# Attention on one core: row maxima from half differences, exponentials of two banks at once, values in 65 columns, and projections in score places

## The chip, the core and the metric

The kernel runs on one core of one Trainium2 chip. A core has a matrix engine (TensorE, PE in the rows; PEld is its loading of weights), a vector engine (VectorE, DVE), a scalar engine with table functions (ScalarE, ACT), a general one (GpSimd, POOL), and SyncE (SP), which here issues DMAs. TensorE writes into the eight banks of PSUM, each 512 fp32 columns wide. Each engine works through its own list of instructions in the order in which it is written; engines wait for each other through semaphores. The metric is the device time of one execution in microseconds.

## What is computed

```python
def reference(x, ctx, lenS2, ...):
    x = x + xattn(layernorm(x), ctx, ctx, lenS2, ...)  # 16 heads of 64, width 256
    x = x + ffn(layernorm(x), ...)                     # best 2 of 8 experts, 512 hidden
    return x

def xattn(query, key, value, lengths, ...):
    q = rope(layer_norm(query) @ Wq + bq)              # 2048 queries, by heads
    k = rope(layer_norm(key) @ Wk + bk)                # 1601 keys
    v = layer_norm(value) @ Wv + bv
    scores = einsum('bhqd,bhkd->bhqk', q, k) / sqrt(64)
    scores = where(arange(1601) < lengths, scores, -inf)
    return einsum('bhqk,bhkd->bhqd', softmax(scores), v) @ Wo + bo
```

The change touches `xattn` alone. The number of valid keys is an input: a list of instructions is written for each of 10 to 13 key tiles of 128, and the chip chooses one. In the runs shown it is the one for 10 tiles, 1280 keys.

## The kernel before

**Numbers in halves.** Operands of matmuls are bf16. Where more is needed, a number is a high and a low half: `XH`, `XL` the normalised inputs, `CHI`, `CLO` the normalised context, `w_hi`, `w_lo` the weights, `Q1`, `Q2`, `K1`, `K2` the queries and keys of a head (`K1` holds the high half over the low half, `K2` the high half and a row of ones that takes the row maximum, kept as a row of `Q2`, from the scores). `VV` holds the low half, the high half and a column of ones, 129 columns.

**Stages.** Preparation (normalising, rope tables, transposes) ends before 57.5 us in the profiled execution, attention follows until 1019 us, then come the output projection and the experts, which the change leaves as they are. Attention goes by head pairs: a loop over seven pairs, and the last pair written out behind it, without projections of a next one. A pair has eight *blocks* (two heads, four groups of 512 queries); a block has five *slots* m = 0 to 4 of two key tiles each.

**A slot.** TensorE writes scores for two key tiles into the banks `sc0` and `sc1` (lines 570 and 571, two matmuls of 512 columns for each); ScalarE takes one exponential of 512 columns for each tile into `prob` (708). The low half of `prob` is made by VectorE in slots m = 0, 2, 4 (812) and by GpSimd in m = 1, 3 (887); the high half is read in place. Two slots later (`LAG`) TensorE multiplies with the values (`times_v`): for each of eight query quarters of 128 a matmul of 129 columns (609) and one of 65 (611), summed in `pv`, which has two banks. After the block ScalarE copies `pv` out, VectorE inverts the sums (817), GpSimd adds the two halves and multiplies (899, 902), and SyncE stores.

**The maximum.** The maximum over keys that softmax takes away is found beforehand from rough scores of high and low halves, one block ahead. A *part* is 128 queries by 427 keys (583, into one of three banks `mx`), and VectorE reduces each (800) to a column of `part_max`; a block has twelve parts, spread over the slots. `max_column` (806) joins them, `max_row` turns them with four small matmuls into a row in slot m = 3, and ScalarE copies it, negated, into `Q2` (720): once in a block. In slot m = 3 TensorE does `max_row` first, then scores, then parts; in the others the first part, scores, the other parts.

**Projections.** While a pair is worked on, the next pair's projections are made in eleven *units*: four of queries (512 columns), four of keys (320), three of values (four, four and two key tiles), each into the one bank `pj` (552, 557). What belongs to unit k is hooked to slot `hook_slot(k)` of the 40 in a pair, on every engine: ScalarE empties `pj` (674), SyncE swaps rows by DMA for rope, VectorE multiplies with cosines, GpSimd with sines (876), VectorE adds (`turn`), ScalarE takes the high half (683), GpSimd the low half (881), and SyncE loads the finished `Q`, `K` and `VV` of the next pair (`load_q`, `load_k`, `load_v`; 963 is one of the key load). Keys past the valid ones are replaced by the first key in `turn`. `need(engine, semaphore, ...)` is a wait for a count.

The code that the diff touches:

## Time and profile before

| | |
|---|---|
| times of three runs | 1374.50, 1378.71, 1379.44 us; median 1378.71 |
| the profiled execution | 1380.57 us, span 1378.7 us |
| mean granted clock of TensorE | 0.916 |
| attention | about 107 to 1019 us |

A profile shows one execution. The span goes from its first to its last instruction. Rows give an engine's busy time, the number of instructions in an `x`, and for what ended an engine's idle time the engine and the tile after `<-`. The granted clock is 1.00 at TensorE's full speed and near 0.5 at its lower level.

### The profile page before, as it was taken

The page shows a single profiled execution, that of the slowest core. Times are in us where ns is not written, and L with a number is a line of the kernel's source. Part 1 is how long each engine was busy: PE and PEld are TensorE (multiplying, and loading weights), DVE is VectorE, ACT ScalarE, POOL GpSimd, SP SyncE. Part 2 cuts the span into 40 slices and gives each one's busy share as a digit, 9 for nine tenths or more (in the row PEclk, how much of TensorE's full clock was granted, in tenths as well). Part 3 has the DMA queues.
Part 4 walks back from the last instruction along what each step waited for, and adds up shares of the span by engine and source line. Part 5 has one row for each costly group of instructions (what it writes and reads, how often), then busy time and mean ns, then how long its engine had stood idle before and what let it go on. Part 6 is the DMA issues. An engine that isn't in the chain of part 4 may idle for free. (4 is left out here: it accounts for less than half of the span.)

```text
span 1378.7 us, 31670 instructions
## 1 busy us (share of the span) xinstructions
PE 1100.5 (80%) x10244; PEld 722.2 (52%) x10407; DVE 1056.8 (77%) x1791; ACT 651.0 (47%) x1196; POOL 696.3 (51%) x496
## 2 busy tenths in 40 slices
PE   1648888889879888887988888899958842999992
PEld 0324555556546555555655555566647741666661
DVE  6647998999899799889979989999937761444444
ACT  3524555555555554555555555456636530223230
POOL 0063754765575486457448547755537647000046
PEclk9667999999999999999999999999979965999997
DMA  7043122321412412151141214212038704211134
GB/s 246 16 103 100 36 56 65 101 50 37 131 36 55 125 42 54 29 137 44 40 130 44 57 51 114 51 31 65 13 104 319 252 17 133 70 53 53 53 97 141
DMA packets 99015, 115.58 MB, mean 84 GB/s; under 512 B 45197, under 2 KB 79054, under 8 KB 98638
## 3 DMA queue, kind: packets, MB, share of 16 engines
q1 hardware_dynamic: 88270, 86.92, 23.4%
q10 hardware_dynamic: 7552, 18.51, 4.1%
q0 software_dynamic: 3072, 8.39, 2.0%
q8 instruction: 94, 1.54, 0.5%
q14 instruction: 27, 0.22, 0.1%
HBM read 43.61 MB, written 30.80 MB: 54 GB/s over the span
## 5 line engine op out<-in xcount | busy, mean ns | idle before, releaser
L800 DVE TENSOR_REDUCE part_max<-mx 128x1 f32<-128x427 f32 x768 | 419.5, 592 | 75.0 <-PE mx L583 74.1
L708 ACT ACTIVATE prob<-sc 128x512 f32<-128x512 f32 x640 | 349.4, 595 | 230.5 <-PE sc L571 227.1
L887 POOL TENSOR_TENSOR prob_lo<-prob 128x1024 bf16<-128x1024 f32 x128 | 251.5, 1965 | 270.5 <-ACT prob L708 270.5
L583 PE MATMUL mx<-K,Q 128*128 128x427 bf16 x768 | 244.2, 360 | 85.2 <-DVE part_max L800 55.2
L609 PE MATMUL pv<-VV,prob 128*128 128x129 bf16 x2560 | 276.0, 224 | 1.8 <-POOL prob_lo L887 1.6
L611 PE MATMUL pv<-VV,prob_lo 128*128 128x65 bf16 x2560 | 266.8, 196 | 0.0
L571 PE MATMUL sc<-Q,K 65*128 65x512 bf16 x640 | 252.6, 395 | 9.5 <-issue 4.4
L812 DVE TENSOR_TENSOR prob_lo<-prob 128x1024 bf16<-128x1024 f32 x192 | 254.2, 1324 | 7.1 <-ACT prob L708 7.0
L609 PEld LDWEIGHTS pv<-VV,prob 128*128 128x128 bf16 x2560 | 238.1, 100 | 34.3 <-issue 4.2
L611 PEld LDWEIGHTS pv<-VV,prob_lo 128*128 128x128 bf16 x2560 | 233.1, 100 | 27.5 <-issue 3.4
L570 PE MATMUL sc<-Q,K 128*128 128x512 bf16 x519 | 205.2, 395 | 0.5 <-ACT prob L708 0.5
L583 PEld LDWEIGHTS mx<-K,Q 128*128 128x128 bf16 x768 | 75.9, 99 | 177.3 <-DVE part_max L800 78.5
L1557 PE MATMUL p<-we_hi,xT 128*128 x286 | 97.3, 386 | 5.9 <-issue 5.1
L571 PEld LDWEIGHTS sc<-Q,K 65*128 65x128 bf16 x640 | 64.3, 100 | 60.6 <-issue 6.1
L1374 POOL DMA_INDIRECT yrows<-expert_outputs,slot x16 | 16.0, 998 | 153.7 <-issue 153.4
L570 PEld LDWEIGHTS sc<-Q,K 128*128 128x128 bf16 x640 | 63.9, 100 | 52.9 <-issue 6.5
L876 POOL TENSOR_TENSOR by_sin<-q32s,ropeq 128x512 f32<-128x512 f32 x32 | 62.0, 1938 | 48.5 <-DMA q32s<-q 47.5
L674 ACT ACTIVATE q<-pj,bqk 128x512 f32<-128x512 f32 (+1 forms) x64 | 38.8, 607 | 94.6 <-PE pj L552 94.6
L881 POOL TENSOR_TENSOR next_q_lo<-turned,next_q_hi 128x512 bf16<-128x512 f32 x32 | 54.5, 1703 | 33.7 <-ACT next_q_hi L683 33.6
L1140 POOL TENSOR_TENSOR we_lo<-we,we_hi 128x1536 bf16<-128x1536 f32 x16 | 50.4, 3154 | 39.0 <-ACT we_hi L1126 38.9
L1502 DVE COPY hT<-pht 128x512 bf16<-128x512 bf16 x39 | 16.6, 425 | 69.6 <-PE pht L1569 69.6
L899 POOL TENSOR_TENSOR o_sum<-o_raw 128x256 f32<-128x256 f32 x64 | 56.8, 887 | 17.3 <-DVE rden L817 17.3
(186 smaller groups left out, 1858.9 us busy)
## 6 DMA issues: line engine op xcount, KB each, us to landing
we<-in_w_exp ACTq DMA_DIRECT2D x16, 768.0 KB, 5.8
q32s<-q SPq DMA_DIRECT2D x128, 64.0 KB, 2.0
Q<-next_q_hi SPq DMA_DIRECT2D x32, 256.0 KB, 3.6
attention_out<-o_out SPq DMA_DIRECT2D x64, 128.0 KB, 2.0
o_in<-attention_out SPq DMA_DIRECT2D x16, 512.0 KB, 5.6
expert_inputs<-zeros SPq DMA_DIRECT2D x7, 768.0 KB, 5.3
expert_outputs<-zeros SPq DMA_DIRECT2D x7, 768.0 KB, 6.8
VV<-next_v SPq DMA_DIRECT2D x16, 322.5 KB, 3.8
```

The source lines that it names most:

```text
L570: pe.matmul(sc[n % 2][:], K1[a][:, k], Q1[a][:, q], start=True, stop=False)
L571: pe.matmul(sc[n % 2][:], K2[a][:, k], Q2[a][:, q], start=False, stop=True).then_inc(scores_ready, 1)
L583: ins = pe.matmul(mx[:, bank, 0:pl.width], Q1[a][:, c * QC + qt * P:c * QC + (qt + 1) * P], K1[a][:, k0:k0 + pl.width], start=True, stop=True)
L609: pe.matmul(pv[:, qt // 2, at:at + VW], hi[:, 2 * qt * P + 1:2 * (qt + 1) * P:2], VV[a][:, t, :], start=t == 0 and qt % 2 == 0, stop=False ...
L611: ins = pe.matmul(pv[:, qt // 2, at + HD:at + VW], prob_lo[:, s % PRING, j, qt * P:(qt + 1) * P], VV[a][:, t, HD:VW], start=False, stop=t ...
L708: act.activation(prob[:, s % PRING, j, :], sc[n % 2][:], ACT.Exp, scale=HD ** -0.5).then_inc(exp_done, 1)
L800: dve.tensor_reduce(part_max[:, b_ % 2, qt, h:h + 1], mx[:, pl.part_banks(qt, h)[0]:pl.part_banks(qt, h)[-1] + 1, 0:pl.width], mybir.AxisL ...
L812: dve.tensor_tensor(prob_lo[:, s % PRING, 0:g, :], prob[:, s % PRING, 0:g, :], hi_half(prob[:, s % PRING, 0:g, :])[:, :, 1::2], ALU.subtra ...
L876: pool.tensor_tensor(by_sin[:, 0:n], q32s[:, u % 4, 0:n], (ropeq, ropek)[kind][:, 1, cols], ALU.mult).then_inc(sin_done, 1)
L887: pool.tensor_tensor(prob_lo[:, s % PRING, 0:g, :], prob[:, s % PRING, 0:g, :], hi_half(prob[:, s % PRING, 0:g, :])[:, :, 1::2], ALU.subtr ...
L899: pool.tensor_tensor(o_sum[:], o_raw[:, i % 2, :, 0:HD], o_raw[:, i % 2, :, HD:2 * HD], ALU.add).then_inc(o_summed, 1)
L1557: ins = pe.matmul((p1, p3)[which][:], xT[:, i % 2, h, d, :], w[:, bass.ds(expert, 1), at:at + FF].rearrange("p a c -> p (a c)"), start=n = ...
```

## The change

Eight things are altered, all in attention and in the preparation for it.

1. A part is now 128 queries by 640 keys: `mx_first` is the rough score of 320 keys of the first half, `mx_diff` the product with `KD`, the difference of the second half's keys and the first half's. ScalarE rectifies `mx_diff` into `above` (757), and VectorE adds `above` to `mx_first` and takes the maximum in one instruction (838). A block has eight parts. `mx_diff` is one bank, `mx_first` and `above` are two each.
2. `sc0` and `sc1` are two banks each, and one exponential of 1024 columns does a slot.
3. `pv` is one bank: three matmuls of 65, 64 and 65 columns sum both halves in place, and VectorE alone makes the output from it.
4. A unit takes a place in the ring of score banks (`placed`), ahead of the values of its slot. The hooks lie in slots 6, 9, ..., 36, and not two in each block.
5. VectorE's cosines read the unit's bank directly; GpSimd takes the high halves of queries, keys and weights that ScalarE took.
6. GpSimd makes the key difference (`key_rise`), and the key load has a fourth DMA.
7. The replacement of keys past the valid ones moves to the preparation: `KHI`, `KLO`, and a correction of the cosines.
8. In slot m = 3 the scores stand first, then `max_row`, then the parts.

In the diff the second `part` is VectorE's; here `hook_slot(k)` becomes 6 + 3 k.

```diff
     def hook_slot(self, k):
-        return self.groups * (1 + k // 2) + (0, 2)[k % 2]
+        return self.groups + 1 + self.hook_step * k
...
+    def placed(self, last):
+        place, at = {}, self.lead
+        for s in range(BLOCKS * self.groups + LAG):
+            place["slot", s] = at
+            at += 1
+            for u in range(self.units):
+                if s == self.hook_slot(u) and not last:
+                    place["unit", u] = at
+                    at += 1 + self.pad * (u == self.units - 1)
+        return place
...
+                dve.tensor_tensor(ropek[:, 0, :], ropek[:, 0, :], invalid[:], ALU.add)
...
+                for h, (part, whole) in enumerate(((CHI, KHI), (CLO, KLO))):
+                    for d in range(DT):
+                        dve.scalar_tensor_tensor(out=whole[:, d, :], in0=invalid[:], scalar=first_key[:, h, d:d + 1],
+                                                 in1=part[:, d, :], op0=ALU.mult, op1=ALU.add)
...
-        sc = [pb(f"sc{i}", [P, QC]) for i in range(2)]
-        pv = pb("pv", [P, 2, 512])
-        mx = pb("mx", [P, 3, 512])
-        pj = pb("pj", [P, 512])
+        sc = [pb(f"sc{i}", [P, 2, QC]) for i in range(2)]
+        pv = pb("pv", [P, 512])
+        mx_first = pb("mx_first", [P, 2, 512])
+        mx_diff = pb("mx_diff", [P, 512])
...
                     def part(p, b_, n):
...
-                        need(pe, part_read, p, BLOCKS * pl.block_parts, pl.block_parts * b_ + len(pl.parts) * qt + h + 1)
-                        for bank, k0 in zip(pl.part_banks(qt, h), pl.parts[h]):
-                            ins = pe.matmul(mx[:, bank, 0:pl.width], Q1[a][:, c * QC + qt * P:c * QC + (qt + 1) * P],
-                                            K1[a][:, k0:k0 + pl.width], start=True, stop=True)
-                        ins.then_inc(part_ready, 1)
+                        need(pe, above_made, p, BLOCKS * pl.block_parts, done)
+                        need(pe, part_read, p, BLOCKS * pl.block_parts, done - 1)
+                        pe.matmul(mx_diff[:, 0:pl.kc], Q1[a][:, cols], KD[a][:, keys], start=True, stop=True).then_inc(diff_ready, 1)
+                        pe.matmul(mx_first[:, n % 2, 0:pl.kc], Q1[a][:, cols], K1[a][:, keys], start=True, stop=True).then_inc(part_ready, 1)
...
                     def times_v(p, s):
...
-                                pe.matmul(pv[:, qt // 2, at:at + VW], hi[:, 2 * qt * P + 1:2 * (qt + 1) * P:2], VV[a][:, t, :],
-                                          start=t == 0 and qt % 2 == 0, stop=False, skip_group_check=True)
-                                ins = pe.matmul(pv[:, qt // 2, at + HD:at + VW], prob_lo[:, s % PRING, j, qt * P:(qt + 1) * P],
-                                                VV[a][:, t, HD:VW], start=False, stop=t == pl.kt - 1, skip_group_check=True)
+                                pe.matmul(out, hi_q, VV[a][:, t, HD:VW], start=t == 0 and qt == 0, stop=False, skip_group_check=True)
+                                pe.matmul(out[:, 0:HD], hi_q, VV[a][:, t, 0:HD], start=False, stop=False, skip_group_check=True)
+                                ins = pe.matmul(out, prob_lo[:, s % PRING, j, qt * P:(qt + 1) * P], VV[a][:, t, HD:VW],
+                                                start=False, stop=t == pl.kt - 1, skip_group_check=True)
...
+                    def slot(p, s, last):
+                        if not behind:
+                            for b_, n in parts[:1]:
+                                part(p, b_, n)
                         if not (last and s >= BLOCKS * pl.groups):
+                            scores(p, s, last)
+                        if behind and not (last and pl.row_block(s) >= BLOCKS):
                             max_row(p, pl.row_block(s))
+                        for b_, n in parts[0 if behind else 1:]:
+                            part(p, b_, n)
+                        for u in range(pl.units):
+                            if not last and s == pl.hook_slot(u):
+                                project(p + 1, u, 1)
                         if s >= LAG:
                             times_v(p, s - LAG)
...
+                    def exps(p, s, last):
+                        act.activation(prob[:, s % PRING, 0:g, :], sc[pl.slot_place(s, last) % 2][:, 0:g, :], ACT.Exp,
+                                       scale=HD ** -0.5).then_inc(sc_read, 1)
+                    def rise(p, b_, n):
+                        done = pl.block_parts * b_ + n
+                        need(act, diff_ready, p, BLOCKS * pl.block_parts, done + 1)
+                        need(act, part_read, p, BLOCKS * pl.block_parts, done - 1)
+                        act.activation(above[:, n % 2, 0:pl.kc], mx_diff[:, 0:pl.kc], ACT.Relu).then_inc(above_made, 1)
...
                     def part(p, b_, n):
...
-                        dve.tensor_reduce(part_max[:, b_ % 2, qt, h:h + 1], mx[:, pl.part_banks(qt, h)[0]:pl.part_banks(qt, h)[-1] + 1, 0:pl.width],
-                                          mybir.AxisListType.XY, ALU.max).then_inc(part_read, 1)
+                        dve.tensor_tensor_reduce(above[:, n % 2, 0:pl.kc], mx_first[:, n % 2, 0:pl.kc], above[:, n % 2, 0:pl.kc],
+                                                 1.0, -3e38, ALU.add, ALU.max,
+                                                 part_max[:, b_ % 2, n // 2, n % 2:n % 2 + 1]).then_inc(part_read, 1)
...
+                    def key_rise(pair, least=0):
+                        need(pool, qk_hi_made, pair, QK_UNITS, QK_UNITS, least)
+                        for a in range(2):
+                            need(pool, k_loaded[a], pair, 64, 0, least)
+                        pool.tensor_tensor(next_kd[:, 0:2 * pl.kc], next_hi[1][:, 2 * pl.kc:4 * pl.kc], next_hi[1][:, 0:2 * pl.kc],
+                                           ALU.subtract).then_inc(kd_made, 1)
...
                     def load_k(pair, a):
-                        need(sp, qk_lo_made, pair, QK_UNITS, 8, 0 if isinstance(pair, int) else 1)
+                        need(sp, kd_made, pair, 1, 1, 0 if isinstance(pair, int) else 1)
...
+                        sp.dma_start(KD[a][0:HD, 0:n // 2], next_kd[r, 0:n // 2]).then_inc(k_loaded[a], 16)
```

**TensorE, a slot with two parts (m = 1).** Before, it stands so, with names as in the code and the semaphores that a row waits for in brackets (`part_read` comes from VectorE, `exp_done` from ScalarE):

```order
L583 MATMUL mx<-K1_0,Q1_0 128x427 [waits part_read]
L147 REGISTER_ALU [waits row_made]
L570 MATMUL sc0<-Q1_0,K1_0 128x512 [waits exp_done]
L571 MATMUL sc0<-Q2_0,K2_0 128x512
L147 REGISTER_ALU
L570 MATMUL sc1<-Q1_0,K1_0 128x512 [waits exp_done]
L571 MATMUL sc1<-Q2_0,K2_0 128x512
L147 REGISTER_ALU
L583 MATMUL mx<-K1_0,Q1_0 128x427 [waits part_read]
```

The same slot now, with the first row of the values behind it:

```order
L638 MATMUL mx_diff<-KD_0,Q1_0 128x320 [waits part_read,above_made]
L639 MATMUL mx_first<-K1_0,Q1_0 128x320
L161 REGISTER_ALU
L620 MATMUL sc0<-Q1_0,K1_0 128x512 [waits sc_read]
L621 MATMUL sc0<-Q2_0,K2_0 128x512
L620 MATMUL sc0<-Q1_0,K1_0 128x512
L621 MATMUL sc0<-Q2_0,K2_0 128x512
L161 REGISTER_ALU
L638 MATMUL mx_diff<-KD_0,Q1_0 128x320 [waits part_read,above_made]
L639 MATMUL mx_first<-K1_0,Q1_0 128x320
L161 REGISTER_ALU
L665 MATMUL pv<-VV_0,prob 128x65 [waits lo_dve]
```

A part is two matmuls now and waits for ScalarE (`above_made`) beside VectorE; the scores of a slot have one wait and not two.

**ScalarE, slot m = 3 and the start of m = 4.** Before, the row copy, then the exponentials:

```order
L720 ACTIVATE Q2_0<-mx 1x512 [waits row_ready]
L147 REGISTER_ALU
L147 REGISTER_ALU [waits pv_done]
L708 ACTIVATE prob<-sc0 128x512 [waits scores_ready]
L147 REGISTER_ALU
L708 ACTIVATE prob<-sc1 128x512 [waits scores_ready]
```

Now, with the slot's own exponential first and that of m = 4 last:

```order
L749 ACTIVATE prob<-sc1 128x1024 [waits scores_ready,pv_done]
L161 ISA
L762 ACTIVATE Q2_0<-mx_diff 1x512 [waits row_ready]
L161 REGISTER_ALU
L161 REGISTER_ALU [waits diff_ready]
L757 ACTIVATE above<-mx_diff 128x320 [waits part_read]
L161 REGISTER_ALU
L757 ACTIVATE above<-mx_diff 128x320 [waits part_read,diff_ready]
L161 REGISTER_ALU
L757 ACTIVATE above<-mx_diff 128x320 [waits part_read,diff_ready]
L161 REGISTER_ALU
L749 ACTIVATE prob<-sc0 128x1024 [waits scores_ready,pv_done]
```

The row copy moved behind the exponential, and the rectifiers of this slot's two parts and of the next slot's first one stand between the two exponentials.

**GpSimd around slot 33, the end of the key units.** The slot's low half, the last key's halves, the new difference, the next slot's low half (`next_kd` is what SyncE loads into `KD`, on `kd_made`):

```order
L953 TENSOR_TENSOR prob_lo<-prob 128x1024 [waits sc_read]
L161 REGISTER_ALU
L937 CAST next_k_hi<-turned 128x320 [waits turn_done]
L939 TENSOR_TENSOR next_k_lo<-turned,next_k_hi 128x320 [waits qk_hi_made]
L947 TENSOR_TENSOR next_kd<-next_k_hi 128x640 [waits k_loaded1,k_loaded0,qk_hi_made]
L161 REGISTER_ALU
L953 TENSOR_TENSOR prob_lo<-prob 128x1024 [waits sc_read]
```

TensorE in the same slot, whose part is the first to need the next pair's keys (`k_loaded0`):

```order
L621 MATMUL sc0<-Q2_1,K2_1 128x512
L161 REGISTER_ALU [waits above_made]
L646 MATMUL mx_diff<-ident_b,max_col 1x128 [waits col_made]
L646 MATMUL mx_diff<-ident_b,max_col 1x128 x3
L161 REGISTER_ALU
L161 REGISTER_ALU [waits q_loaded0]
L638 MATMUL mx_diff<-KD_0,Q1_0 128x320 [waits above_made,part_read,row_made,k_loaded0]
L639 MATMUL mx_first<-K1_0,Q1_0 128x320
```

Before, the last key unit's low half stood at slot 27 and the load at 28, five slots ahead of this part.

## Rows read from the trace of the kernel before

**Rows 1.** The page, busy time and share of the span by engine.

```profile
PE 1100.5 (80%) x10244; PEld 722.2 (52%) x10407; DVE 1056.8 (77%) x1791; ACT 651.0 (47%) x1196; POOL 696.3 (51%) x496
```

**Rows 2.** Windows: stretch, length, PE, PEld, DVE, ACT, POOL busy, clock, DMA share, GB/s.

```profile
107.20:927.20 820.00, 709.60 (x7063) 452.43 (x7182) 743.59 (x1139) 444.94 (x830) 488.23 (x340) 0.95 0.27 66
927.20:1002.50 75.30, 73.11 (x799) 47.90 (x812) 71.52 (x120) 46.33 (x85) 41.60 (x29) 1.00 0.17 39
```

**Rows 3.** Timeline, line 720: start, us, engine, line; idle time and releaser in brackets.

```profile
107.17 0.58 ACT L720 ACTIVATE Q<-mx 1x512 bf16<-1x512 f32 x1 [12.87 <-PE mx L591]
...
927.17 0.59 ACT L720 ACTIVATE Q<-mx 1x512 bf16<-1x512 f32 x1 [0.81 <-PE mx L591]
...
1002.45 0.58 ACT L720 ACTIVATE Q<-mx 1x512 bf16<-1x512 f32 x1 [0.75 <-PE mx L591]
```

**Rows 4.** Groups by line and form: count, busy us, mean ns, idle before, releaser.

```profile
L800 DVE TENSOR_REDUCE part_max<-mx 128x1 f32<-128x427 f32 x768 | 419.5, 592 | 75.0 <-PE mx L583 74.1
L708 ACT ACTIVATE prob<-sc 128x512 f32<-128x512 f32 x640 | 349.4, 595 | 230.5 <-PE sc L571 227.1
...
L1492 DVE TENSOR_TENSOR hid<-act_s,p 128x512 f32<-128x512 f32 x39 | 26.8, 687 | 41.3 <-PE p L1557 41.3
...
L1111 ACT ACTIVATE OH<-ot 128x1024 bf16<-128x1024 f32 x16 | 16.2, 1014 | 16.2 <-PE ot L1190 15.0 <-POOL we_lo L1140 1.2
...
L806 DVE TENSOR_REDUCE max_col<-part_max 128x4 bf16<-128x12 f32 x64 | 10.6, 166 | 2.9
```

**Rows 5.** Timeline of TensorE and ScalarE, at a row copy and at a score tile.

```profile
107.81 2.79 PE L583 MATMUL mx<-K,Q 128*128 128x427 bf16 x6 [0.68 <-ACT Q L720]
...
565.34 0.38 PE L571 MATMUL sc<-Q,K 65*128 65x512 bf16 x1
...
565.76 1.09 ACT L708 ACTIVATE prob<-sc 128x512 f32<-128x512 f32 x2 [1.19 <-PE sc L571]
565.78 0.38 PE L571 MATMUL sc<-Q,K 65*128 65x512 bf16 x1
```

**Rows 6.** Timeline of TensorE: key projection, value projection, values.

```profile
626.69 0.30 PE L552 MATMUL pj<-CHI,w_hi 128*128 128x320 bf16 x1
...
627.37 0.30 PE L552 MATMUL pj<-CHI,w_lo 128*128 128x320 bf16 x1
...
659.50 0.22 PE L557 MATMUL pj<-w_hi,CHI 128*128 128x128 bf16 x1
...
660.79 0.22 PE L557 MATMUL pj<-w_hi,CLO 128*128 128x128 bf16 x1
...
1007.95 0.22 PE L609 MATMUL pv<-VV,prob 128*128 128x129 bf16 x1
1008.01 0.19 PE L611 MATMUL pv<-VV,prob_lo 128*128 128x65 bf16 x1
1008.04 0.22 PE L609 MATMUL pv<-VV,prob 128*128 128x129 bf16 x1
```

**Rows 7.** Timeline of a key load, and two POOL groups by form.

```profile
94.38 0.79 POOL L881 TENSOR_TENSOR next_k_lo<-turned,next_k_hi 128x320 bf16<-128x320 f32 x1 [1.89 <-ACT next_k_hi L683]
...
96.34 0.60 SPq L963 DMA_DIRECT2D K<-next_k_hi  x1
...
99.55 1.75 PE L583 MATMUL mx<-K,Q 128*128 128x427 bf16 x4 [6.08 <-DMA K<-next_k_hi]
...
L887 POOL TENSOR_TENSOR prob_lo<-prob x128: 1887/1894/2342, 116.1 to 1013.1; 128x1024 bf16<-128x1024 f32 x128
...
L432 POOL CAST w_hi<-w x1: 824/824/824, 19.3 to 19.3; 128x768 bf16<-128x768 f32 x1
```

**Rows 8.** Timeline at the loop's return; a window of PE with its clock.

```profile
584.47 0.35 PE L583 MATMUL mx<-K,Q 128*128 128x427 bf16 x1 [2.64 <-issue]
...
597.40:600.50 3.10, 2.88 (x14) 0.51 1.09 383
```

**Rows 9.** Groups, a two-input pass of the preparation.

```profile
L421 DVE TENSOR_TENSOR ropek<-ropeq,valid 128x1664 f32<-128x1664 f32 x2 | 3.7, 1883 | 0.0
```

More of the change, by code:

```diff
@@ L81, in __init__, with slot_place, unit_place, unit_before @@
         self.parts_at = [list(range(sum(each[:j]), sum(each[:j + 1]))) for j in range(self.groups)]
+        self.hook_step = (BLOCKS * self.groups - self.groups - 5) // (self.units - 1)
+        self.places = [self.placed(last) for last in (False, True)]
+    def placed(self, last):
[8 more added lines that the diff above has]
+        return place
+    def slot_place(self, s, last):
+        return self.places[last]["slot", s]
+    def unit_place(self, u):
+        return self.places[False]["unit", u]
+    def unit_before(self, place):
+        for u in range(self.units):
+            if self.unit_place(u) == place - 2:
+                return u
+        return None
     def tiles_of(self, s):
@@ L91, in parts_of @@
         ahead, at = (2, m - self.groups + 2) if m >= self.groups - 2 else (1, m + 2)
-        return [(i + ahead, n // len(self.parts), n % len(self.parts)) for n in self.parts_at[at]]
-    def part_banks(self, qt, h):
-        n = len(self.parts[h])
-        first = (len(self.parts) * qt + h) % self.part_slots * n
-        return range(first, first + n)
+        return [(i + ahead, n) for n in self.parts_at[at]]
     def column_block(self, s):
@@ L566, in scores @@
                             need(pe, row_made, p, BLOCKS, i + 1)
-                        for n, t in pl.tiles_of(s):
+                        place = pl.slot_place(s, last)
+                        need(pe, sc_read, p, pl.turns, place - 1)
+                        before = None if last else pl.unit_before(place)
+                        if before is not None:
+                            need(pe, unit_taken, p, pl.units, pl.units + before + 1)
+                        if s < LAG:
+                            need(pe, unit_taken, p, pl.units, pl.units)
@@ L635, in pair @@
                             slot(p, s, last)
-                            for u in range(pl.units):
-                                if not last and s == pl.hook_slot(u):
-                                    project(p + 1, u, 1)
                     pe.sem_inc(pv_done, PRING)
@@ L688, in v_hi @@
+                        need(act, unit_ready, pair, pl.units, QK_UNITS + v + 1, least)
                         if v == 0:
@@ L907, in slot @@
                         if m in pl.pool_groups and not (last and s >= BLOCKS * pl.groups):
[L908 to L910 removed]
+                            low(p, s, last)
                     def pair(p, last):
```

404 lines of the change are left out of this document (202 added, 202 removed).

## The prediction

> **What bounds the kernel now.** First the page's busy line [rows 1]: TensorE 80%, VectorE 77% of the span, averages that name no bound. So the attention stage comes next, cut at ScalarE's row copy of line 720, which runs once in a block [rows 3]. Its 1st start is at 107.17 us, its 57th at 927.17, its 64th at 1002.45. The first 56 blocks, during which the next pair's projections are made, take 820.0, so 117.1 us for a pair of eight blocks; the seven blocks behind, without projections, take 75.28, so 10.75 each. A pair thus pays 117.1 - 86.0 = 31 us for the projections. The reader is to see in the two stretches [rows 2] that VectorE is busy 91% and 95% of them, and that TensorE stands beside it with 87% and 97%: without projections both are full. VectorE's largest group is the reduction of the score maxima, 768 x 0.592 us [rows 4]; it is what the change makes smaller.
>
> **TensorE's own work afterwards.** A slot is one pair of key tiles, a block five slots, m = 0 to 4. Starts of 512-column matmuls lie 0.22 apart (565.34 to 565.78 holds two) [rows 5], those of 320 columns 0.136 (626.69 to 627.37 holds five) [rows 6]. So the scores of a slot take 4 x 0.2175 = 0.87 and one part of the maximum (difference and first half) 0.27. For the values a 129-column matmul is followed in 0.06 and a 65-column one in 0.03, 0.09 together [rows 6]; three of 65, 64 and 65 columns make 3 x 0.03 = 0.09 too, 0.72 a slot. Eight parts, five slots and the maximum row (four of 128 columns, 0.22): 8 x 0.27 + 5 x (0.87 + 0.72) + 0.22 = 10.3 us a block. The columns are the same as before (12 parts of 427 are 8 of 640), so the change spares VectorE but gives TensorE no room: a plain block can't go much below 10.3.
>
> **The new round trip.** The difference bank `mx_diff` is single: TensorE writes it for part n+1 only when ScalarE has rectified part n (`above_made`), and both engines work in their written order. Prices: ScalarE starts 0.42 after the start of a score tile's last matmul (565.34, 565.76); a 320-column one lasts 0.30 instead of 0.38, so there 0.34. TensorE starts 0.055 after ScalarE's end (107.17 + 0.585, then 107.81) [rows 3, 5]. An exponential of 1024 elements is taken as the 1024-element copy from PSUM, 1.02; 512 elements more cost 0.42, so 192 fewer than 512 cost 0.16 less and a rectifier of 320 takes 0.60 - 0.16 = 0.44 [rows 4]. The slots at full clock:
> m = 1 and 4 (part, scores, part): the last score matmul starts at 0.27 + 0.65 = 0.92, the exponential runs from 1.34 to 2.36, and only behind it in ScalarE's queue the rectifier of the second part, 2.38 to 2.82; the next slot's difference starts at 2.88. TensorE's own work ends at 2.13: 0.75 idle.
> m = 0 and 2 (one part): 0.27 + 0.87 + 0.72 = 1.86. At m = 2 I add 0.10, because the single value bank is now emptied by VectorE, behind its second part of m = 1.
> m = 3 (scores, maximum row, two parts): the first part waits for `row_made`, and the row's copy now stands behind the exponential. Exponential 1.07 to 2.09, copy to 2.70, difference at 2.75, rectified at 3.53, second difference at 3.59, values until 4.58. TensorE is idle for 1.66 and 0.57.
> Sum: 2 x 2.88 + 1.86 + 1.96 + 4.58 = 14.2 us for a plain block, against 10.75. Shorter rectifiers (0.33) would make it 13.8, VectorE late for a part 15.
>
> **VectorE and GpSimd.** A part costs VectorE a two-input pass over 320 columns, at most the 0.69 of 512 columns in line 1492 and scaled 0.49, and a one-column read of the accumulator, at most the 0.17 of line 806: 8 x 0.66 = 5.3 us a block against 12 x 0.592 = 7.1 [rows 4]. In the last pair VectorE was busy 71.5 us in seven blocks, 10.2 each; 1.8 less and some 0.4 for the output it takes over leave about 8.8 of 14.2, so it is no longer the bound. GpSimd gives the output away and takes the high-half casts, off the path but for one place below.
>
> **Projections.** They now fill score places, ahead of the values of slots 6, 9, ..., 36. A query unit is 6 x 0.2175 = 1.30, a key unit 6 x 0.136 = 0.81, four value tiles 24 x 0.056 = 1.33, two 0.67 [rows 6]. At m = 1 and 4 the idle 0.75 hides as much; elsewhere all is on the path. In the order of the units: 0.55 + 0.55 + 1.30 + 1.30 + 0.81 + 0.06 + 0.06 + 0.81 + 1.33 + 1.33 + 0 = 8.1 us a pair. VectorE's cosines or turns stand before its output at m = 1, or make it late for a part, at some five of the eleven units, 0.5 to 1.5 each: I take 4 (bounds 0 and 7). Here the change wins: 12 us instead of 31.
>
> **The key load.** Slot 33 (block 6, m = 3) holds the first part of the next pair's block 0, which needs the new keys. Their load stood at slot 28. Now the last key split and the key difference stand in GpSimd's queue at slot 33 itself, behind that slot's low part, and `load_k` waits for them. From the slot's start: exponential until 2.09, low part 1.89 until 4.0, cast 0.4 (0.82 for 768 elements), split 0.79, difference of 640 elements 1.4 (between the split's 0.79 for 320 and twice that): 6.7. From GpSimd's end (95.17) to TensorE's first use (99.55) three key DMAs took 4.4, and a fourth adds an issue of 0.6: 11.7 [rows 7]. TensorE would have started at 2.75, so it idles 9.0 us more in each of seven pairs (bounds 6, if GpSimd gets there sooner, and 12, if DMAs crowd). After a shorter gap in TensorE's work the granted clock fell to 0.51, its lower level, over one stretch [rows 8]: 2 us a pair, bounds 0 and 4. The loop's return, 2.64 idle [rows 8], stays, and costs 2 beyond the 0.75.
>
> **Before the loop.** `KHI` and `KLO` and the cosine correction add five passes of 1664 elements to VectorE's preparation, 1.9 each in line 421 [rows 9], and attention starts when all engines have ended it: 9.5 us. The key difference and a fourth key DMA add 2. Together 12; the eight first parts, now serial at 0.34 + 0.44 + 0.055, take 6.7, about what 12 reductions took.
>
> **Sum.** A pair: 8 x 14.2 + 12 + 9 + 2 + 2 = 138.6, less 117.1 is 21.5, x 7 = 150. Seven plain blocks: 7 x 3.45 = 24. Preparation 12. On the profiled execution's 1380.6 us (span 1378.7) that makes 1566; the median of the runs is 2 lower, and rounded down I say 1560.
>
> **Rivals.**
> A, the forecast: 1500 to 1630. Chance 0.62.
> B, the keys are there in time: 9 + 2 less in each of seven pairs, 1487. For it: GpSimd is busy only 488 of 820 us [rows 2]. Against it: its low part of slot 33 waits for that slot's exponential and stands in front. Chance 0.13.
> C, weight loads set the pace of the values: at the 0.056 of 128-column matmuls, each with a load of its own, 24 take 1.34 a slot, 0.62 more at m = 0, 2 and 3, so 63 x 1.9 = 117 and 1680 in all. Against it: the 65-column rows have a load each too and are followed in 0.03 [rows 6]. Chance 0.10. The Trainium skill (TensorE: Matmul & The Clock Gate, Back-to-back issue gap) gives about 81 ns for each matmul of 128 columns in such a stream; by it the values would take 1.94 us a slot and the kernel about 1850 us. The rows with 0.056 and 0.03 don't bear that out.
> D, the other sign: the round trips hide and TensorE's own work sets the pace. 63 x 10.3 + 7 x (8.1 + 2) = 720 against 895, so 1380.6 - 175 + 12 = 1220. What decides is whether exponential and rectifier end before TensorE is through the second part and the values: it takes 1.2 from the last score matmul's start, they 0.42 + 1.48. The order puts the second rectifier behind the exponential, which speaks against it. Chance 0.08.
> E, gain at the projections and loss in plain blocks cancel, about 1380: plain blocks would take 11.2. Chance 0.07.
>
> **How the numbers follow.** A measurement here can't tell less than about 0.5% from no change. Faster: D and 0.02 of E, 0.10. Same: 0.03 of E. Slower: A, B, C and 0.02 of E, 0.87. The range, 1455 to 1660, takes in B, A and most of the bounds; it leaves out D, E and half of C, 0.20.
>
> **What would show it.** Right: TensorE idle before `mx_diff`, released by ScalarE, some 3.8 us a block; starts of the row copy 14 us apart in the last pair; one gap of 8 to 12 us a pair before the first `mx_diff` of the new keys, released by a DMA; VectorE busy under 80% of the loop; value matmuls still 0.09 a group. Wrong: plain blocks near 11 us (D, E), no gap at the keys (B), values above 1.2 a slot (C), or parts of 1 us and more on VectorE, which would bind again.

## The result, and the profile after

The changed kernel takes 1645.03 us (median of ten runs, 1633.57 to 1653.69), the kernel before 1375.72 beside it: a ratio of 1.195, 95% interval 1.1914 to 1.1986. Slower was forecast, at 1560 in a range of 1455 to 1660; the time lies inside, 85 us above the forecast and 15 above rival A's own upper bound of 1630.

The page's busy line answers to [rows 1]: VectorE fell from 77% to 53%, as the change meant, and TensorE fell with it, from 80% to 72% of a longer span.

```profile
span 1643.9 us, 39253 instructions
PE 1185.9 (72%) x13035; PEld 781.0 (48%) x13223; DVE 863.7 (53%) x2080; ACT 761.4 (46%) x1253; POOL 588.2 (36%) x447
```

ScalarE's row copy (now line 762), the 1st, 57th, 58th, 59th and 64th of 64, in the timeline, answers to [rows 3]:

```profile
121.17 0.58 ACT L762 ACTIVATE Q<-mx_diff 1x512 bf16<-1x512 f32 x1 [1.65 <-PE mx_diff L646]
...
1166.64 0.58 ACT L762 ACTIVATE Q<-mx_diff 1x512 bf16<-1x512 f32 x1
...
1182.48 0.58 ACT L762 ACTIVATE Q<-mx_diff 1x512 bf16<-1x512 f32 x1
1196.73 0.58 ACT L762 ACTIVATE Q<-mx_diff 1x512 bf16<-1x512 f32 x1
...
1271.40 0.58 ACT L762 ACTIVATE Q<-mx_diff 1x512 bf16<-1x512 f32 x1
```

Attention starts 14.0 us later (121.17 against 107.17). The loop's 56 blocks take 1045.5 us, so 149.35 a pair and not 117.1; the last seven take 104.76 and not 75.28. What follows attention is 3.8 us shorter. 14.0 + 225.5 + 29.5 - 3.8 = 265.2, the growth of the span.

The windows of the loop, of the last seven blocks, of two of these, and of the block behind a key load, with the columns of [rows 2]:

```profile
121.17:1166.64 1045.47, 785.72 (x9476) 505.74 (x9616) 557.70 (x1383) 542.03 (x883) 396.34 (x300) 0.88 0.22 54
1166.64:1271.40 104.76, 84.31 (x1127) 54.09 (x1146) 55.99 (x154) 62.12 (x99) 26.50 (x14) 0.95 0.12 27
1182.48:1196.73 14.25, 11.23 (x157) 7.25 (x160) 7.99 (x22) 8.88 (x14) 3.78 (x2) 1.00 0.49 112
1196.73:1212.43 15.70, 12.91 (x158) 8.00 (x160) 7.98 (x22) 8.87 (x14) 3.79 (x2) 0.89 0.04 9
551.15:569.21 18.06, 15.67 (x193) 11.24 (x196) 9.19 (x26) 9.30 (x18) 1.89 (x1) 0.84 0.09 27
```

No engine is full any more: VectorE is busy 53% of the loop, TensorE 75%. And the granted clock fell, from 0.95 to 0.88 in the loop. The third and the fourth row are two blocks with the same work in the same order: 14.25 us at 1.00, 15.70 at 0.89.

The groups that answer to [rows 4], by line:

```profile
L838 DVE CUSTOM_DVE_ANT_0 above<-mx_first,above 128x320 f32<-128x320 f32 x512 | 249.7, 489 | 467.4 <-ACT above L757 466.2
...
L749 ACT ACTIVATE prob<-sc 128x1024 f32<-128x1024 f32 x320 | 327.7, 1024 | 283.1 <-PE sc L621 283.1
...
L757 ACT ACTIVATE above<-mx_diff 128x320 f32<-128x320 f32 x512 | 222.9, 435 | 248.4 <-PE mx_diff L638 245.1
```

VectorE now stands idle 467 us, nearly all of it for ScalarE's rectifier, where it had 75 us of idle time in front of its reductions.

**The round trip, as priced.** TensorE, ScalarE and VectorE at the end of slot m = 3 of the last pair, in the timeline:

```profile
1195.68 1.02 ACT L749 ACTIVATE prob<-sc 128x1024 f32<-128x1024 f32 x1 [0.76 <-PE sc L621]
1196.73 0.58 ACT L762 ACTIVATE Q<-mx_diff 1x512 bf16<-1x512 f32 x1
...
1197.37 0.31 PE L638 MATMUL mx_diff<-KD,Q 128*128 128x320 bf16 x1 [1.47 <-ACT Q L762]
...
1197.72 0.44 ACT L757 ACTIVATE above<-mx_diff 128x320 f32<-128x320 f32 x1 [0.40 <-PE mx_diff L638]
...
1198.21 0.31 PE L638 MATMUL mx_diff<-KD,Q 128*128 128x320 bf16 x1 [0.39 <-ACT above L757]
...
1198.34 0.49 DVE L838 CUSTOM_DVE_ANT_0 above<-mx_first,above 128x320 f32<-128x320 f32 x1 [2.16 <-ACT above L757]
...
1198.55 0.19 PE L667 MATMUL pv<-VV,prob_lo 128*128 128x65 bf16 x1
...
1198.58 0.19 PE L665 MATMUL pv<-VV,prob 128*128 128x65 bf16 x1
...
1198.76 0.08 DVE L838 DVE_READ_ACCUMULATOR2_ANT part_max<- 128x1 f32 x1
...
1199.01 0.24 PE L667 MATMUL pv<-VV,prob_lo 128*128 128x65 bf16 x1
...
1199.06 0.25 PE L665 MATMUL pv<-VV,prob 128*128 128x65 bf16 x1
```

The reader is to follow the queue: the row's copy stands behind the exponential, the difference behind the copy, the second difference behind the rectifier. TensorE waits 1.47 and 0.39 us. Behind these waits the values begin with starts 0.03 us apart and half a microsecond later go on 0.05 apart: the clock has gone to its lower level in the middle of a slot.

**The key load**, slot 33 of the third pair, on GpSimd, SyncE and TensorE:

```profile
542.22 1.89 POOL L953 TENSOR_TENSOR prob_lo<-prob 128x1024 bf16<-128x1024 f32 x1 [4.08 <-ACT prob L749]
544.06 0.45 POOL L937 CAST next_k_hi<-turned 128x320 bf16<-128x320 f32 x1
544.59 0.79 POOL L939 TENSOR_TENSOR next_k_lo<-turned,next_k_hi 128x320 bf16<-128x320 f32 x1
545.33 1.39 POOL L947 TENSOR_TENSOR next_kd<-next_k_hi 128x640 bf16<-128x640 bf16 x1
546.75 0.51 SPq L1017 DMA_DIRECT2D K<-next_k_hi  x1
...
548.57 0.60 SPq L1020 DMA_DIRECT2D KD<-next_kd  x1
...
551.15 0.45 PE L638 MATMUL mx_diff<-KD,Q 128*128 128x320 bf16 x1 [9.81 <-DMA KD<-next_kd]
```

TensorE's longest waits, by what ended them (total us, times, longest):

```profile
PE mx_diff L638 <- DMA KD<-next_kd: 80.1, 8, 11.6
PE mx_diff L638 <- ACT Q L762: 68.8, 48, 1.5
PE mx_diff L638 <- ACT above L757: 61.8, 146, 0.5
PE mx_diff L638 <- issue: 31.9, 14, 3.6
...
PE pv L665 <- DVE o_out L861: 27.7, 29, 1.6
```

Of the eight waits for the key DMA the longest, 11.6, lies ahead of the loop; the seven in it take 9.6 to 9.8 each.

### The profile page after: what moved, and what is told of

Its sections match the earlier page's. It is cut to its first block and busy times, and to the rows that moved or that the text cites. A ratio compares the mean times of both kernels' runs of the same rounds, so it can differ in the third digit from the quotient of the medians.

```text
span 1643.9 us, 39253 instructions
## 1 busy us (share of the span) xinstructions
PE 1185.9 (72%) x13035; PEld 781.0 (48%) x13223; DVE 863.7 (53%) x2080; ACT 761.4 (46%) x1253; POOL 588.2 (36%) x447
## 5 line engine op out<-in xcount | busy, mean ns | idle before, releaser
L838 DVE CUSTOM_DVE_ANT_0 above<-mx_first,above 128x320 f32<-128x320 f32 x512 | 249.7, 489 | 467.4 <-ACT above L757 466.2
L749 ACT ACTIVATE prob<-sc 128x1024 f32<-128x1024 f32 x320 | 327.7, 1024 | 283.1 <-PE sc L621 283.1
L638 PE MATMUL mx_diff<-KD,Q 128*128 128x320 bf16 x512 | 169.4, 331 | 248.9 <-DMA KD<-next_kd 80.1
L757 ACT ACTIVATE above<-mx_diff 128x320 f32<-128x320 f32 x512 | 222.9, 435 | 248.4 <-PE mx_diff L638 245.1
L665 PE MATMUL pv<-VV,prob 128*128 128x65 bf16 x2560 | 292.5, 200 | 28.8 <-DVE o_out L861 27.7
L666 PE MATMUL pv<-VV,prob 128*128 128x64 bf16 x2560 | 292.0, 200 | 0.0
L665 PEld LDWEIGHTS pv<-VV,prob 128*128 128x128 bf16 x2560 | 252.1, 103 | 67.2 <-issue 42.9
L666 PEld LDWEIGHTS pv<-VV,prob 128*128 128x128 bf16 x2560 | 251.8, 102 | 19.8 <-issue 1.1
L638 PEld LDWEIGHTS mx_diff<-KD,Q 128*128 128x128 bf16 x512 | 52.5, 103 | 321.9 <-ACT above L757 107.6
L639 PE MATMUL mx_first<-K,Q 128*128 128x320 bf16 x512 | 168.5, 329 | 0.0
L620 PEld LDWEIGHTS sc<-Q,K 128*128 128x128 bf16 x640 | 68.2, 107 | 66.5 <-issue 14.2
L820 DVE TENSOR_TENSOR turned<-by_cos,by_sin 128x512 f32<-128x512 f32 (+1 forms) x64 | 62.0, 969 | 18.0 <-POOL next_q_lo L939 9.3
```

The costliest lines, as they stand in the source:

```text
L620: pe.matmul(sc[place % 2][:, j, :], K1[a][:, k], Q1[a][:, q], start=True, stop=False)
L638: pe.matmul(mx_diff[:, 0:pl.kc], Q1[a][:, cols], KD[a][:, keys], start=True, stop=True).then_inc(diff_ready, 1)
L665: pe.matmul(out, hi_q, VV[a][:, t, HD:VW], start=t == 0 and qt == 0, stop=False, skip_group_check=True)
L666: pe.matmul(out[:, 0:HD], hi_q, VV[a][:, t, 0:HD], start=False, stop=False, skip_group_check=True)
L749: act.activation(prob[:, s % PRING, 0:g, :], sc[pl.slot_place(s, last) % 2][:, 0:g, :], ACT.Exp, scale=HD ** -0.5).then_inc(sc_read, 1)
L757: act.activation(above[:, n % 2, 0:pl.kc], mx_diff[:, 0:pl.kc], ACT.Relu).then_inc(above_made, 1)
```

## The experiments

All are variants of the changed kernel; the ratio stands against the kernel before, run beside them. That kernel's median moved between 1373.81 and 1377.33 us from one group of runs to the next, so steps of a few us are judged by the ratios.

**Is the missing time the clock?** Matmuls that nobody reads fill the waits of slots m = 3 and m = 4:

```diff
+                    def fill(count, start=False):
+                        for _ in range(count):
+                            pe.matmul(pv[:, QT * (HD + 1):512], ident_b[:], XH[:, 0, 0:512 - QT * (HD + 1)],
+                                      start=start, stop=False, skip_group_check=True)
...
+                        if behind:
+                            fill(12)
                         for b_, n in parts[0 if behind else 1:]:
                             part(p, b_, n)
+                            if behind and n == 0:
+                                fill(3)
...
                             times_v(p, s - LAG)
+                        if s % pl.groups == pl.groups - 1:
+                            fill(3)
...
+                    fill(1, True)
```

> The changed kernel with matmuls put into TensorE's idle time that nobody reads: 12 behind the maximum row in slot m = 3, 3 between its two parts, 3 at the end of m = 4, each 252 columns (some 0.107 us at full clock), into columns of the value bank that are otherwise unused. Order and waits stay. Theory 1: the 85 us by which the change cost more than the sum are TensorE's clock, which falls behind the idle 1.47 and 0.39 us of slot m = 3 (half clock for 266 us of the loop's 1045, before 87 of 820). Then the clock stays up in blocks without another long gap, the last pair's blocks are all near 14.3 us, and the time falls by 50 to 90 us, to 1555 to 1595, though TensorE does more. Theory 2: the excess lies in waits of their own (VectorE late, projections): the time stays within 10 us of 1645 or rises.

1601.46 us, ratio 1.1628 (1.1602 to 1.1653): 44 us less than the change, by more work for TensorE. Its windows of the loop and of the last seven blocks:

```profile
121.69:1123.69 1002.00, 845.66 (x10455) 566.51 (x10616) 561.10 (x1383) 542.50 (x882) 397.00 (x300) 0.94 0.23 56
1123.69:1223.97 100.28, 92.90 (x1228) 61.63 (x1247) 56.01 (x154) 62.16 (x99) 26.51 (x14) 1.00 0.13 28
```

The clock of the last blocks is 1.00, and seven take 100.28, 14.33 each: the 14.2 of the sum. The time missed the expected 1555 to 1595 by 6 us; at 0.94 the loop still has low clock in it, around the key load, the loop's return and the waits for VectorE's output, which the fillers leave open.

To fill the key gap as well, e11 adds 80 such matmuls in slot 33 (`if behind and parts and parts[0][0] == BLOCKS: fill(80)`).

> As e1_fill, and 80 more such matmuls (8.5 us at full clock) in slot 33, ahead of the first part that needs the next pair's keys; the keys come no sooner. Theory 1 (TensorE's clock is what the sum lacked: in e1_fill 140 us less at half clock gave 43 us, 0.31 for each): the low clock behind the key gap goes too, the 126 us that are left in e1_fill's loop fall to 60 or less, and the time by another 15 to 25 us, to 1576 to 1586. Theory 2 (fillers cost what they give, or the keys are held up by something that the clock does not touch): within 8 us of 1601.

1592.97 us, ratio 1.156 (1.1517 to 1.1602). Its loop:

```profile
121.15:1116.03 994.88, 908.19 (x11175) 613.04 (x11176) 560.04 (x1383) 542.03 (x882) 396.76 (x300) 0.97 0.23 57
```

The time is 8.5 us less, about half of the least that theory 1 expected, and the loop 7 us shorter at 0.97; the intervals of the two ratios just touch, so the run by itself hardly tells the two theories apart. Part of the gain was lost to the matmuls themselves: the first part with the new keys starts 4.44 to 4.88 us after GpSimd's end, where 4.43 is enough, so they ran past the keys' arrival, by 2 us in the seven pairs. Both fills together give back 50.6 us of the loop, 43.5 of them in e1.

**The waits one by one.** e2 puts the units into every second slot, and so the key load eight slots ahead of its use:

```diff
-        self.hook_step = (BLOCKS * self.groups - self.groups - 5) // (self.units - 1)
+        self.hook_step = (BLOCKS * self.groups - self.groups - 5) // (self.units - 1) - 1
...
-                            if s == pl.hook_slot(9) + 1:
+                            if s == max(pl.hook_slot(9) + 1, pl.groups * CH + 2):
                                 load_k(p + 1, 0)
```

> The changed kernel with the units' hooks in every second slot (6, 8, ..., 26) and not every third, so that the key difference is made in slot 24 and the key load stands in 25, eight slots before TensorE needs it; loads not before slot 22, where the last block of the old head has been stored. Theory 1 (the key load is on the path): the gap of 10 to 11.6 us before the first part of a pair shrinks to the 1.5 of other blocks, 8.5 us in seven pairs, 60 us, and the low clock behind it goes too, 3 to 5 us a pair: 1645 falls to 1550 to 1590. Theory 2 (denser units bring the loss back, since VectorE's cosines and turns make it late for parts): less than 30 us gained, with new waits for VectorE at the parts.

1552.55 us, ratio 1.1267 (1.1239 to 1.1295), 92 less. No wait for the key DMA is left in the loop. The denser units brought no new wait for VectorE at the parts. Its loop:

```profile
121.67:1077.99 956.32, 760.82 (x9477) 488.29 (x9616) 565.77 (x1383) 542.46 (x882) 410.76 (x300) 0.93 0.24 59
```

e3 has the row first in slot m = 3, on TensorE and on ScalarE:

```diff
+                        if behind and not (last and pl.row_block(s) >= BLOCKS):
+                            max_row(p, pl.row_block(s))
                         if not (last and s >= BLOCKS * pl.groups):
                             scores(p, s, last)
-                        if behind and not (last and pl.row_block(s) >= BLOCKS):
-                            max_row(p, pl.row_block(s))
```

> The changed kernel with the maximum row ahead of the scores in slot m = 3, on TensorE, and its copy ahead of the exponential on ScalarE, as before the change. Theory 1 (the round trip of the row behind the exponential costs 1.47 us a block): TensorE's slot m = 3 goes from 4.6 to about 3.8 us, 0.8 x 64 = 50 us, and half of the falls of the clock go with it, 20 to 40 us: 1555 to 1595. Theory 2: the row then waits for VectorE's maximum column, or the rectifier behind the exponential is late instead: less than 20 us gained, with the wait at the next part.

1562.09 us, ratio 1.1335 (1.1302 to 1.1368), 83 less. The last blocks take 13.60 each, 0.7 less than the 14.33 at full clock of e1: the slot, by nearly the 0.8 worked out. The rest up to 14.97 is the clock, which stays up there now: all seven take 13.5 to 13.9.

```profile
1097.33:1192.51 95.18, 77.95 (x1103) 51.63 (x1120) 56.49 (x155) 61.37 (x98) 26.50 (x14) 1.00 0.14 32
```

Part of the wait moved, as theory 2 had it, without taking the gain: the rectifier behind the exponential is now waited for 109.5 us in all (61.8 in the changed kernel).

e4 has ScalarE's second rectifier of slots m = 1 and 4 ahead of the exponential:

```diff
                         if not behind:
-                            for b_, n in parts[:1]:
+                            for b_, n in parts:
                                 rise(p, b_, n)
...
-                        for b_, n in parts[0 if behind else 1:]:
-                            rise(p, b_, n)
+                        if behind:
+                            for b_, n in parts:
+                                rise(p, b_, n)
```

> The changed kernel with ScalarE's second rectifier ahead of the exponential in slots m = 1 and m = 4. Theory 1 (the rectifier behind the exponential holds TensorE 0.33 to 0.5 us at the next slot's first part): two waits of a block go, 0.9 x 64 = 55 us: about 1590, range 1570 to 1610. Theory 2: the exponential, 0.6 us later, holds the low halves and the values back, and the loss is the same: within 10 us of 1645.

1569.31 us, ratio 1.1393 (1.1368 to 1.1417), 76 less. Four of the last seven blocks take 12.94 to 13.10, three 14.5, as three of the changed kernel's seven were longer by as much: the gap of slot m = 3 stays in this kernel and still brings the clock down.

```profile
1110.62:1206.25 95.63, 81.89 (x1127) 54.50 (x1146) 56.59 (x154) 60.68 (x99) 26.51 (x14) 0.95 0.13 29
```

**Together.** e7 has e2, e3 and e4 in one.

> The three orders of the single runs together: key load early, maximum row first, rectifiers ahead of the exponential in m = 1 and 4. Theory 1 (three separate waits, each with its own falls of the clock): the gains of 92, 83 and 76 us add up to 251, 1394 us, within 25. Theory 2 (part of each gain is the same clock, which all three bring back): they overlap by a quarter or more, 1440 us or above; or, the other way, with all gaps gone the low clock goes altogether, 1370 or below.

1420.34 us, ratio 1.0343 (1.0313 to 1.0373): 225 of the 251 less, one us beyond theory 1's bound. The three overlap by a tenth. Plain blocks take 12.24, a loop pair 119.1, and the clock of the loop is 0.98.

e5 has the early keys and another order in every slot, so that values lie between two uses of the difference bank:

```diff
-                        if not behind:
-                            for b_, n in parts[:1]:
-                                part(p, b_, n)
+                        if behind and not (last and pl.row_block(s) >= BLOCKS):
+                            max_row(p, pl.row_block(s))
                         if not (last and s >= BLOCKS * pl.groups):
                             scores(p, s, last)
-                        if behind and not (last and pl.row_block(s) >= BLOCKS):
-                            max_row(p, pl.row_block(s))
-                        for b_, n in parts[0 if behind else 1:]:
+                        for b_, n in parts[:1]:
                             part(p, b_, n)
...
                             times_v(p, s - LAG)
+                        for b_, n in parts[1:]:
+                            part(p, b_, n)
```

> Key load early, and every slot in the order maximum row, scores, first part, unit, values, second part, so that 0.9 us of TensorE's own work lies between two uses of the difference bank; ScalarE has row copy, first rectifier, exponential, second rectifier. Theory 1 (the round trip through the one bank is the bound, and TensorE's own 10.3 us a block are the floor): a plain block falls to 10.4 to 11.2, the wait for the row's copy (1.47) and for the rectifier (0.4) vanish from the slots, a loop pair takes 105 to 115, and the time is 1280 to 1380. Theory 2 (ScalarE, 9 us a block in one queue, or VectorE takes over as the bound): plain blocks stay over 12 and the time over 1430, with waits for the exponential's low halves at the values.

1421.42 us, ratio 1.0326 (1.0296 to 1.0356), outside theory 1's 1280 to 1380 and short of theory 2's 1430; a plain block takes 11.62, a loop pair 120.6. The waits of slots for ScalarE ahead of `mx_diff` are down to 3.8 us in all, and others stand there: VectorE's output of a block, 63.1 us in 47 waits, and VectorE's freeing of the units' banks.

```profile
PE pv L665 <- DVE o_out L859: 63.1, 47, 2.8
...
PE sc L620 <- DVE next_v L825: 12.9, 7, 1.8
PE sc L621 <- DVE next_v L825: 11.6, 7, 1.8
PE sc L620 <- DVE by_cos L809: 10.7, 14, 1.5
```

e8 moves VectorE's `output(p, i - 1)` from the end of slot m = 1 to between its two parts.

> As e5_turn, and VectorE makes the output of a block between its two parts of slot m = 1 and not behind them. Theory 1 (the single value bank holds TensorE up while VectorE is late with the output, 28 us in all in the changed kernel): 10 to 25 us less than e5_turn. Theory 2 (with the parts spread, the output is no longer waited for, or the second part is late instead): within 8 us of e5_turn.

1406.31 us, ratio 1.0223 (1.0198 to 1.0247): 15 less, as theory 1 had it. What waits longest now is the maximum row, for VectorE's column, 46.2 us in 60 waits. e9 takes the parts out of slot m = 2 (two each in m = 3, 4, 0 and 1: `each = [self.block_parts // n + (j < self.block_parts % n) for j in range(n)] + [0]` with n = 4).

> As e8_turn_out, with a block's eight parts two by two in the slots m = 3, 4, 0 and 1 and none in m = 2, so that the maximum column is there before the row is asked for. Theory 1 (in e8_turn_out the row's wait for VectorE's column, 46 us in 60 waits, is what is left above TensorE's own 10.3 us a block): plain blocks fall from 11.34 to 10.4 to 10.7, the time by 35 to 50 us, to 1355 to 1370, at or just below the kernel before. Theory 2 (VectorE, with two parts and a low half in m = 4 and 0, is late for a part instead): within 15 us of 1406.

1389.16 us, ratio 1.0088 (1.006 to 1.0116): 17 less and not 35 to 50, nor within the 15 of theory 2. The column's wait went down to 3.5 us, but plain blocks only from 11.34 to 11.29, and the waits for VectorE's output (24.2, before 0.5) and cosines (19.2, before 9.4) took most of its place. So the time lies between the theories, and each saw a part of it. e10 makes a unit's emptying and cosines ahead of the second part, on ScalarE and on VectorE:

```diff
+                        for b_, n in parts[:1]:
+                            part(p, b_, n)
+                        for k in range(pl.units):
+                            if not last and s == pl.hook_slot(k):
+                                if k < QK_UNITS:
+                                    cosines(p + 1, k, 1)
+                                else:
+                                    v_lo(p + 1, k - QK_UNITS, 1)
+                        if m == 1 and s > pl.groups:
+                            output(p, i - 1)
+                        for b_, n in parts[1:]:
+                            part(p, b_, n)
```

> As e9_parts, and ScalarE empties a unit's bank, and VectorE makes its cosines or low halves, ahead of the slot's second part and not at the end of the slot. Theory 1 (scores wait 34 us in all until VectorE has freed a unit's bank): 15 to 35 us less than e9_parts, and such waits fall below 10 us. Theory 2 (VectorE's order only moves the wait to the parts): within 10 us of e9_parts.

1370.12 us, ratio 0.9936 (0.9913 to 0.996): 19 less, and now below the kernel before. The waits for a unit's bank fell as theory 1 had it; the row's wait for the column is back at 24.9 us, in 15 waits. e12 adds, ahead of the loop, `split(0, k - 2)` for `split(0, k - 3)` on GpSimd.

> As e10_units, and ahead of the loop GpSimd splits a unit right behind the next unit's sines, one turn earlier, so that VectorE's turn of a unit no longer waits for it. Theory 1 (the first pair's eight units go at GpSimd's pace, 1 us of each idle): the first row copy moves from 121.4 to 113 to 116 us, the time by 5 to 8 us, to 1362 to 1365, 0.9 to 1.1% under the kernel before. Theory 2 (the chain through the swaps' DMAs sets the pace): within 2 us of 1370.

1364.82 us, ratio 0.9921 (0.9899 to 0.9942): 5 less, but by the ratio only some 2, and the two intervals overlap, so the time alone does not show the step. The profile does: the first row copy comes at 117.23, not by 116 as expected, but 4.2 ahead of e10's 121.39. This is the lowest time of all, 0.8% under the kernel before. Its windows of the loop and of the last seven blocks:

```profile
117.23:909.23 792.00, 715.03 (x9613) 471.56 (x9614) 566.16 (x1383) 516.51 (x881) 421.00 (x300) 0.96 0.28 71
909.23:988.26 79.03, 76.25 (x1121) 50.83 (x1121) 55.66 (x155) 58.40 (x98) 26.50 (x14) 1.00 0.16 35
```

TensorE is busy 96% of the last blocks at 1.00, and a block takes 11.29, more than the 10.75 of before [rows 3]. The whole gain but 2 us is in the loop, 792.0 us against 820.0, 28 less; the last seven blocks take 3.8 of it back and the later start of attention 10.1. In those blocks one wait is left, once a block, for VectorE's output ahead of the values of m = 2:

```profile
941.08 0.38 PE L619 MATMUL sc<-Q,K 65*128 65x512 bf16 x1
941.84 0.20 PE L663 MATMUL pv<-VV,prob 128*128 128x65 bf16 x1 [0.39 <-DVE o_out L857]
```

## Why the prediction was right, and what it mis-sized

**The bound.** Right. The change relieved VectorE (a part takes 0.489 + 0.082 us, 0.571 where the sum had 0.66, and VectorE is busy 53% of the loop), gave TensorE no room, and put a round trip through one bank into every block. e3, e4 and e5 took pieces of that trip away, and the time went with each. That the time lies in the stated range owes something to luck all the same: it is above rival A's own 1630, and the range reached to 1660 for half of C, which did not happen.

**A plain block, 14.2 us.** Right at full clock: 14.25 in the window above. By slots, from the starts in that block: m = 4 and 1 2.81 (2.88 in the sum), m = 0 1.89 (1.86), m = 2 some 2.05 (1.96), m = 3 some 4.66 (4.58). The exponential at 1.02 and the rectifier at 0.44 were met to the hundredth. The sign "some 3.8 us a block" of idle time reads 3.0 in the profile (14.25 less 11.23), because the profile counts a matmul to its end (0.30 for 320 columns) and the sum to the next start (0.136).

**The key load, 9 us.** Right, and by the steps it was made of: low part 1.89, cast 0.45, split 0.79, difference 1.39, then 4.43 from GpSimd's end to TensorE's first use, where the sum had 4.4 + 0.6 = 5.0. The fourth DMA did cost: by the landings in the trace it comes, in each of the loop's seven loads, some 4.36 us after the first issue, 0.4 behind the third. What was too long is the 4.4, taken ahead of attention [rows 7], where three loads land 4.10 after the first issue; in the loop of before three land after 3.94. The idle time was 9.8 us where 1.7 + 9.0 had been worked out. e2 gives 92 us for it, more than 63, and the mean clock of its loop is 0.93 against 0.88. How much of the 29 is the clock was not measured apart; an estimate: its loop has some 116 us less at the lower level, and at the rate of e1 (140 less for 43.5) that makes 36, enough for all of it.

**The clock, "2 us a pair, bounds 0 and 4". This is the step that failed.** It was tied to the key load's gap alone. The rows show that in the last pair, where there is no key load, three blocks of seven are 1.4 us longer, at a clock of 0.89, behind waits of 1.47 and 0.39 us in slot m = 3. A mean of 0.88 over the loop, between levels of 1.00 and 0.50, is a quarter of it at the lower one, about 250 us; before it was 0.95 [rows 2], a tenth, about 80 us. With those waits filled (e1), and the key gap too (e11), the loop gave back 50.6 us, and the last blocks 4.5 of the 5.5 that the sum lacked there. That is 7.2 us a pair, against the 2 that the sum had and its bound of 4, so 5.2 of the 10.7 that a pair lacked, 37 of 75 us. The fillers only add work to TensorE and leave order and waits alone, so that this part was the clock is shown, clearly for the 43.5 us of e1. That it falls behind the waits of slot m = 3 is shown by e3 and e4: with the row ahead of the scores the last blocks stay at 1.00, with the waits of m = 1 and 4 taken away and that of m = 3 left they are at 0.95. Why the same waits bring it down in three blocks of seven and not in the other four, no run shows. The Trainium skill (TensorE: Matmul & The Clock Gate, A second HAM failure mode: psum-queue depth-cycling) tells that short idle times between groups of matmuls, repeated, make the clock go to and fro between the two levels. The trace agrees, with blocks at 0.89 and at 1.00 in the last pair.

The rows that the price of 2 was taken from had also been read too quickly. Behind the return's 2.64 idle at 584.47 [rows 8] the clock stayed at 1.00 until 597.0; the wait just ahead of the low stretch there is another one, of 2.47 us, for GpSimd. (At other returns of that kernel the clock did fall, as at 467.29, behind 3.35 idle.)

```profile
595.82 0.39 PE L552 MATMUL pj<-XH,w_hi 128*128 128x512 bf16 x1 [2.47 <-POOL w_lo L870]
...
583.00:597.00 14.00, 9.72 (x98) 6.15 (x100) 9.22 (x13) 5.66 (x10) 5.25 (x5) 1.00 0.75 172
```

**The projections, 12 us a pair, and the loop's return, 2.** Too small. In e11, where the clock is up most of the time, a pair takes 142.1, so 28 more than eight plain blocks, where the sum has 23 without its clock term. Where the 28 lie can be read from the starts of the exponentials in e11, slot by slot against the same m in the last pair. Ten units' slots take 8.2 more (6.8 in the sum). Slot 33, with the key load and a unit, takes 10.0 more (10.3). Slots 0 to 4, behind the loop's return, take 4.4 more (2), low clock included. The remaining slots take 5.3 more (4), nearly all in m = 2 of blocks 1, 3, 4 and 6, where TensorE waits for VectorE's output: 27.4 us in the loop, about 4 a pair. That is the lateness that was priced ("some five of the eleven units"). e10 shows that the order of a unit's emptying and the parts is worth 19 us.

**The preparation, 12 us.** 14.0 measured; e12 gives 4.2 of it back by the order on GpSimd.

The sum's misses on the span: 75 in the loop, 5.5 in the last pair, 2 in the preparation, less 3.8 behind attention, make 79 us.

**The rivals.** B (keys in time): the low part did stand in front on GpSimd, as the case against it said. C: at full clock the values go at 0.03 a matmul, 0.74 a slot, against 0.72 in the sum. The 81 ns that the prediction quotes from the Trainium skill (TensorE: Matmul & The Clock Gate, Back-to-back issue gap) are not what this trace shows. D: the second rectifier stands behind the exponential, and TensorE waits for it, 0.49 at a time. Even where nearly every such wait is gone (e9 to e12), a plain block is 11.3 and not 10.3, with TensorE busy 96%. In e12 about 0.55 of this last 1.0 us is the wait for VectorE's output, 0.76 from the last scores' start to the values where 0.22 would do; taking that away was not tried. D's 1220 came out of no order that was run. E needed plain blocks of 11.2, and they took 14.25 at full clock; the later orders, at 11.3 a block, came out where E had put the change, at 1365 to 1389 us.

## What to carry to other kernels

Count TensorE's columns first: this change took work from one full engine while another, as full, kept all of its own, and in the best order that was run it gave 0.8%. When a bank is made single, look in every queue that uses it for what stands in front: an exponential of 1.02 us in front of a row's copy of 0.58 was worth 83 us here, with the clock that came back. Price each new idle time of TensorE twice, once as the wait and once for the low clock behind it, also where the waits are short and come once in a block.

## What had not been expected of the hardware

The clock's fall behind waits of 1.47 and 0.39 us: the block just ahead of one such fall had TensorE busy 11.23 of its 14.25 us, at 1.00. Filler matmuls in those waits kept the clock at 1.00 in the last blocks (e1). The accumulator's read, bounded by 0.17 from [rows 4], took 0.082. And the fourth key load, half as large as the others (80 KB), lands 0.4 us behind the third, less than the 0.6 that it takes to be issued.
